# Attention with two banks for near scores, bias copies on ScalarE's queue, and recurrence norms on ScalarE

## What was changed

The near scores get two banks (`SA`) used in turn, the far scores one (`SB`); TensorE makes the near scores, and VectorE adds the band, one pair ahead. The turned result goes into the second half of the bank that held the result, so `OT` is gone. `exp_done` becomes `ea_done` and `eb_done`. At the start the bias copies go from SyncE's queue to ScalarE's, and the constants of buffers 2 and 3 are copied one batch later and waited for later. In the recurrence both normalizations go from VectorE to ScalarE, with a precomputed shift, and the addition to x goes to GpSimd.

```diff
         Sx = [sc.ps(f"Sx{i}", [P, 2 * S]) for i in range(2)]
-        Se = [sc.ps(f"Se{i}", [P, 2 * S]) for i in range(2)]
+        SA = [sc.ps(f"SA{i}", [P, 2 * S]) for i in range(2)]
+        SB = sc.ps("SB", [P, 2 * S])
         O = [sc.ps(f"O{i}", [P, 2 * S]) for i in range(2)]
-        OT = sc.ps("OT", [P, 2 * S])[:, 0:S]
+        OT = [O[i][:, S:2 * S] for i in range(2)]
...
+                def constants(k, sem):
+                    sp.wait_ge(s["k_cleared"], k + 1)
+                    sp.dma_start(Kp[k][MROW:MROW + 2], w["krows"][0:2]).then_inc(sem, 16)
+                    sp.dma_start(Kp[k][CROW:CROW + 6], w["krows"][2:8]).then_inc(sem, 16)
+                    sp.wait_ge(s["cleared"], k + 1)
                     sp.wait_ge(bias.crows_stored, NPART * 16)
-                    for k in range(BUF):
-                        sp.wait_ge(s["cleared"], k + 1)
-                        sp.wait_ge(s["k_cleared"], k + 1)
-                        sp.dma_start(Kp[k][MROW:MROW + 2], w["krows"][0:2]).then_inc(s["consts"], 16)
-                        sp.dma_start(Kp[k][CROW:CROW + 6], w["krows"][2:8]).then_inc(s["consts"], 16)
-                        sp.dma_start(Qp[k][CROW:CROW + 6], bias.crows).then_inc(s["consts"], 16)
-                    bias.place_band(sp)
+                    sp.dma_start(Qp[k][CROW:CROW + 6], bias.crows).then_inc(sem, 16)
...
-                        constants()
+                        bias.store(sp)
+                        constants(0, s["consts"])
+                        constants(1, s["consts"])
+                    if not causal and b == -2:
+                        constants(2, s["late_consts"])
+                        constants(3, s["late_consts"])
...
                             at = 2 * j % NP
                             wait(act, s["pv_done"], 16 * b + 2 * j + 2 - NP)
-                            if causal:
-                                wait(act, s["se_mm"], 16 * b + 2 * j + 1)
-                            else:
-                                wait(act, s["biased"], 8 * b + j + 1)
-                            nc.scalar.activation(probs[:, at:at + 2, 0:K0Q], pair(0, K0Q), ACT.Exp)\
-                                .then_inc(s["exp_done"], 1)
-                            wait(act, s["se_mm"], 16 * b + 2 * j + 2)
-                            nc.scalar.activation(probs[:, at:at + 2, K0Q:K0Q + K1Q], pair(1, K1Q), ACT.Exp)\
-                                .then_inc(s["exp_done"], 1)
+                            wait(act, s["sa_mm"] if causal else s["biased"], 8 * b + j + 1)
+                            nc.scalar.activation(probs[:, at:at + 2, 0:K0Q], pair(SA[j % 2], K0Q), ACT.Exp)\
+                                .then_inc(s["ea_done"], 1)
+                            wait(act, s["sb_mm"], 8 * b + j + 1)
+                            nc.scalar.activation(probs[:, at:at + 2, K0Q:K0Q + K1Q], pair(SB, K1Q), ACT.Exp)\
+                                .then_inc(s["eb_done"], 1)
...
                         thresholds()
+                        bias.place(act)
...
+                def add_band(b, j):
+                    v.wait_ge(s["sa_mm"], 8 * b + j + 1)
+                    near = pair(SA[j % 2], K0Q)[:, :, 0:BAND]
+                    nc.vector.tensor_tensor(near, near, band[:, 2 * j:2 * j + 2], ALU.add).then_inc(s["biased"], 1)
...
                         if c and not causal:
-                            v.wait_ge(s["se_mm"], 16 * b + 2 * j + 1)
-                            near = pair(0, K0Q)[:, :, 0:BAND]
-                            nc.vector.tensor_tensor(near, near, band[:, 2 * j:2 * j + 2], ALU.add)\
-                                .then_inc(s["biased"], 1)
+                            if j == 0:
+                                add_band(b, 0)
+                            if j < 7:
+                                add_band(b, j + 1)
...
-                def scores(b, k, j):
+                def scores_near(b, k, j):
                     Q, K, h0 = Qp[k], Kp[k], 2 * j
-                    wait(pe, s["exp_done"], 16 * b + 2 * j - 1)
+                    both = pair(SA[j % 2], K0Q)
+                    wait(pe, s["ea_done"], 8 * b + j - 1)
                     for u in range(2):
-                        last = nc.tensor.matmul(pair(0, K0Q)[:, u], K[:, h0 + u, 0:P], Q[:, h0 + u, :],
+                        last = nc.tensor.matmul(both[:, u], K[:, h0 + u, 0:P], Q[:, h0 + u, :],
                                                 start=(u == 0), stop=(u == 1 and not causal))
                     if causal:
-                        last = nc.tensor.matmul(pair(0, K0Q)[:, :, 0:P], identb[:],
+                        last = nc.tensor.matmul(both[:, :, 0:P], identb[:],
                                                 maskk[:].unsqueeze(1).to_broadcast([P, 2, P]), start=False, stop=True)
-                    last.then_inc(s["se_mm"], 1)
-                    wait(pe, s["exp_done"], 16 * b + 2 * j)
+                    last.then_inc(s["sa_mm"], 1)
+
+                def scores_far(b, k, j):
+                    Q, K, h0 = Qp[k], Kp[k], 2 * j
+                    both = pair(SB, K1Q)
+                    wait(pe, s["eb_done"], 8 * b + j)
...
                 def values(b, k, c):
 
                     wait(pe, s["o_ev"], 4 * b + c - 1)
-                    wait(pe, s["exp_done"], 16 * b + 4 * c + 4)
+                    wait(pe, s["cseq"], 3 * (4 * b + c - 1))
+                    wait(pe, s["ea_done"], 8 * b + 2 * c + 2)
+                    wait(pe, s["eb_done"], 8 * b + 2 * c + 2)
...
                 def turn(b, c):
                     wait(pe, s["o_ev"], 4 * b + c + 1)
-                    wait(pe, s["cseq"], 3 * (4 * b + c))
                     for t in range(TB):
-                        last = nc.tensor.transpose(OT[:, t * P:t * P + P], osb[c % 2][:, t * P:t * P + P], ident[:])
+                        last = nc.tensor.transpose(OT[c % 2][:, t * P:t * P + P], osb[c % 2][:, t * P:t * P + P], ident[:])
                     last.then_inc(s["ot_mm"], 1)
...
-                            scores(b, k, j)
+                            if j == 0:
+                                scores_near(b, k, 0)
+                            if j < 7:
+                                scores_near(b, k, j + 1)
+                            scores_far(b, k, j)
...
-                            pe.wait_ge(s["consts"], (BUF if causal else 3 * BUF) * 16)
+                            pe.wait_ge(s["consts"], (BUF if causal else 6) * 16)
                             if not causal:
                                 pe.wait_ge(bias.placed, 16)
+                        if not causal and b == 0 and j == LATE:
+                            pe.wait_ge(s["late_consts"], 6 * 16)
...
-    def place(self, sp):
+    def store(self, sp):
         NPART, N, lparts = self.NPART, self.N, self.lparts
         sp.wait_ge(self.seq, 5)
         sp.dma_start(self.lines.rearrange("i h n -> h i n"), lparts[:]).then_inc(self.stored, 16)
         for i in range(NPART):
             sp.dma_start(self.crows_by_part[:, i].rearrange("c h q -> h c q"),
                          lparts[:, i, 2 * N:3 * N].rearrange("h (c q) -> h c q", c=2)).then_inc(self.crows_stored, 16)
-        sp.wait_ge(self.stored, 16)
-
-        sp.dma_start(self.bmax[:], bass.AP(self.lines.tensor, N + S - self.BAND,
-                                           [[1, P], [3 * N, H], [1, self.BAND]])).then_inc(self.placed, 16)
-
-    def place_band(self, sp):
+
+    def place(self, eng):
         N = self.N
+        eng.wait_ge(self.stored, 16)
+
+        eng.dma_start(self.bmax[:], bass.AP(self.lines.tensor, N + S - self.BAND,
+                                            [[1, P], [3 * N, H], [1, self.BAND]])).then_inc(self.placed, 16)
         for i in range(self.NPART):
-            sp.dma_start(self.bexp[:, i], bass.AP(self.lines.tensor, i * H * 3 * N + S - P,
-                                                  [[1, P], [3 * N, H], [1, self.BAND]])).then_inc(self.band_placed, 16)
+            eng.dma_start(self.bexp[:, i], bass.AP(self.lines.tensor, i * H * 3 * N + S - P,
+                                                   [[1, P], [3 * N, H], [1, self.BAND]])).then_inc(self.band_placed, 16)
...
+                if on(0):
+                    wait(act, nmr_ready, g + 1)
+                    wait(act, yg_ready, 2 * g - 1)
+                    for t in range(G):
+                        nc.scalar.activation(yn[:, t], Y[k][:, t], ACT.Identity, bias=nmr[:, t:t + 1],
+                                             scale=root[:, t:t + 1]).then_inc(yn_ready, 1)
+                if on(3):
+                    b = g + 3
+                    wait(act, xn_used, b - 1)
+                    for t in range(G):
+                        at = b * G + t
+                        nc.scalar.activation(xn[b % 2][:, t], x[:, at], ACT.Identity, bias=shift[:, at:at + 1],
+                                             scale=res["rstd"][:, at:at + 1]).then_inc(xn_ready, 1)
+
```

(82 more changed lines are left out.)

7 lines of the change are left out of this document (2 added, 5 removed).

## The program it belongs to

```python
# first attention: scores plus a learned bias by relative position
q = (h @ Wq + bq).reshape(B, S, H, dh)     # k, v alike
scores = jnp.einsum('bqhd,bkhd->bhqk', q, k) / math.sqrt(dh)
attn = jax.nn.softmax(scores + bias[None], axis=-1)
context = jnp.einsum('bhqk,bkhd->bqhd', attn, v).reshape(B, S, D)
# second attention: the same with a causal mask and a projection
# recurrence, over the normalized x
z = jax.nn.sigmoid(x @ Wz + bz)
h_tilde = x @ Wh + bh
h[t] = (1 - z[t]) * h[t-1] + z[t] * h_tilde[t]
s = swish_beta * h
y = s * jax.nn.sigmoid(s)
out = (y - mean(y)) * rsqrt(var(y) + 1e-5) * gamma + beta
```

## The kernel as it stood

| what | before |
|---|---|
| time, median of 3 runs | 4296.08 us (4294.38 to 4300.59) |
| the profiled execution | 4291.76 us, span 4289.7 us |
| busy over the span | PE 82%, DVE 70%, ACT 44%, POOL 37% |
| 400 to 760 us, first attention | PE 326.81, DVE 291.20, ACT 194.60 of 360 us, granted clock 1.00 |
| 1000 to 1540 us, causal attention | PE 511.91, DVE 380.07, ACT 328.12 of 540 us, granted clock 1.00 |
| 4060 to 4180 us, recurrence | PE 67.15, DVE 117.50, ACT 31.73, POOL 45.65 of 120 us, granted clock 0.63 |
| first and last exponential of near scores | 78.1 and 1542.2 us |
| first and last of the 16 variance steps of the recurrence (L1251) | 4046.7 and 4188.7 us |

### Profiler output for the unedited kernel

The page is one execution under the profiler, slowest core; times in us unless marked ns, Lnnn a source line. Parts: engine busy times, 40 slices in busy tenths (PEclk is TensorE's granted clock), DMA queues, the critical chain, the costliest instruction groups (busy, mean ns, idle before and its releaser), DMA issues. The chain is left out here.

```text
span 4289.7 us, 60121 instructions
## 1 busy us (share of the span) xinstructions
PE 3517.0 (82%) x21245; PEld 2138.2 (50%) x21300; DVE 2998.2 (70%) x6467; ACT 1881.7 (44%) x3383; POOL 1574.8 (37%) x1050
## 2 busy tenths in 40 slices
PE   5899999878999972777558888888859999999757
PEld 3666665556777762444323333333326666666423
DVE  7888887556777746333259999999975666666695
ACT  2555555325666630222146666666632223222224
POOL 2211110442111100688747877787741000011132
PEclk9999999989999975899879999999989999999868
DMA  6333332004444440233322222222220000000001
GB/s 145 85 80 79 79 79 59 1 13 108 98 98 98 99 131 9 40 44 43 71 69 67 79 69 66 64 79 68 66 71 1 1 1 1 1 1 1 10 0 40
DMA packets 196474, 237.43 MB, mean 55 GB/s; under 512 B 37554, under 2 KB 148883, under 8 KB 185924
## 3 DMA queue, kind: packets, MB, share of 16 engines
q1 hardware_dynamic: 170516, 214.93, 19.0%
q0 software_dynamic: 22528, 17.32, 2.9%
q10 hardware_dynamic: 3136, 1.35, 0.1%
HBM read 176.83 MB, written 55.51 MB: 54 GB/s over the span
## 5 line engine op out<-in xcount | busy, mean ns | idle before, releaser
L568 DVE TENSOR_REDUCE a_Mx<-a_Sx 128x2 f32<-128x512 f32 (+1 forms) x1024 | 590.8, 617 | 232.4 <-PE a_Sx L620 135.3
L2141 POOL TENSOR_TENSOR a_inp<-a_dtu,a_Bs 128x1024 f32<-128x1024 f32 x256 | 604.7, 2383 | 94.7 <-DVE a_h L2305 93.4
L2305 DVE TENSOR_TENSOR_SCAN a_h<-a_dA,a_inp 128x1024 f32<-128x1024 f32 x256 | 584.3, 2282 | 5.3 <-ACT a_dA L2233 5.3
L2395 PE MATMUL a_Y<-a_hc,g_ident 128*128 128x512 f32 x1024 | 520.0, 633 | 8.1 <-DVE a_hc L2315 8.0
L413 ACT ACTIVATE a_Pr<-a_Se 128x512 f32<-128x512 f32 x512 | 305.1, 596 | 410.9 <-DVE a_Se L562 219.4
L344 POOL TENSOR_TENSOR a_rest<-a_qk,a_parts 128x512 f32<-128x512 f32 x64 | 75.2, 1175 | 987.5 <-ACT a_parts L396 987.5
L2233 ACT ACTIVATE a_dA<-a_dtA,a_A 128x512 f32<-128x512 f32 x512 | 331.4, 682 | 171.8 <-DVE a_h L2305 171.1
L1957 ACT ACTIVATE f_sg<-f_GB 128x512 f32<-128x512 f32 x272 | 162.4, 597 | 513.5 <-PE f_GB L2007 513.4
L617 PE MATMUL a_Sx<-att_Kp,att_Qp 96*128 96x256 bf16 (+1 forms) x2048 | 347.4, 262 | 48.9 <-DMA att_Qp<-a_crows 26.0
L1902 DVE TENSOR_TENSOR f_sg<-f_sg,f_UB 128x512 f32<-128x512 f32 x256 | 176.2, 688 | 283.1 <-PE f_CB L2014 256.1
L2040 PEld LDWEIGHTS f_OUT<-f_wd,f_hm 128*128 128x128 f32 x2176 | 286.2, 192 | 91.0 <-issue 81.9
(11 more groups left out here) (446 smaller groups left out, 7136.2 us busy)
## 6 DMA issues: line engine op xcount, KB each, us to landing
a_Bs<-a_brows SPq DMA_DIRECT2D x256, 256.0 KB, 3.2
att_Qp<-a_packing SPq DMA_DIRECT2D x192, 192.0 KB
att_Kp<-a_packing SPq DMA_DIRECT2D x192, 192.0 KB
a_packing<-a_parts SPq DMA_DIRECT2D x64, 384.0 KB
a_packing<-a_parts SPq DMA_DIRECT2D x64, 128.0 KB
g_x<-x SPq DMA_DIRECT2D x8, 512.0 KB, 7.3
f_sum<-g_x SPq DMA_DIRECT2D x1, 4096.0 KB, 13.2
f_w<-L_w SPq DMA_DIRECT2D x2, 2048.0 KB
```

The lines of the kernel that those rows point to most:

```text
L568: nc.vector.tensor_reduce(Mx[(k + 2 - (j < LATE)) % 2][:, t, 2 * jj:2 * jj + 2], Sx[t][:, 0:2 * wd].rearrange("p (h q) -> p h q", h=2), AX ...
L2141: nc.gpsimd.tensor_tensor(inp[n % Q][:], dtu[k][:], Bs[n % Q][:].unsqueeze(1).to_broadcast([P, CH, GT]), ALU.mult).then_inc(s["mulB"], 1)
L2305: nc.vector.tensor_tensor_scan(h[n % 2][:].rearrange("p c q -> p (c q)"), dA[m % 2][:].rearrange("p c q -> p (c q)"), inp[n % Q][:].rearra ...
L2395: nc.tensor.matmul(Y[c][:], ident[:], hc[n % Q][:, c], start=(n == 0), stop=(n == N - 1))\
```

## Timing with the edit

Faster: a run takes 2.4% less time than it did.

The changed kernel takes 4195.67 us (median of 4, 4193.78 to 4196.39) against 4295.59 us for the kernel before in the same comparison: ratio 0.9764, 95% interval 0.9752 to 0.9777, 99.9 us less. The forecast was 4236 us, in a range from 4200 to 4264.

The account below looks back on a forecast made before the run. The prediction took the first attention as bound by TensorE and VectorE waiting for each other, the causal attention by busy TensorE, the recurrence by VectorE. Savings of 35 + 5 + 8 + 12 = 60 us gave 4236 us, range 4200 to 4264.

Parts of the forecast that it names:

- four terms: Predicted savings: 35 us in the first attention, 5 in the causal attention, 8 at the start, 12 in the recurrence.
- The first attention: Waits of 17.3 us of 300 make 40 us over 256 pairs; counted as 35 us because maxima still bind VectorE.
- the ring: First attention: VectorE adds bias to the only near bank, ScalarE takes the exponential, then TensorE may refill; 2.73 us a pair.
- VectorE might pace the attention: Slower case: nothing won in attention, recurrence 10.5 us a group, bias band 10 us later; about 4322 us, chance of slower 0.03.
- The causal attention: TensorE already busy and no bias addition to wait for, so only 5 us to win.
- busy 95%: TensorE's busy share in the causal attention, given as a reason for counting only 5 us there.
- The turned results: In the attentions they change banks only; no gain was counted.
- The start: TensorE waited 26.0 us for the last of twelve constant copies; six are now needed, so 8 us won.
- The recurrence: VectorE bound it at about 9.5 us a group of 16; a new 8.7 us sequence saves 16 x 0.8, 12 us.
- 5.2 us a group: Recurrence work VectorE loses: 37.3 us of normalizing, 16.3 of second normalizing and 8.7 of addition in the stretch.
- The chain: Recurrence: statistics 0.9, gated result 0.7, sigmoids 1.4, four norms 0.3 each, three GpSimd passes 1.3 each; 8.1, with handovers 8.7 us.

## Looking back

### Why the prediction was wrong: the waits in the attention were read at the wrong place

The change makes the kernel 99.9 us faster (4295.59 to 4195.67 us), and the main cause is the order of work in the attentions: near scores and bias addition one pair ahead. With one near bank and the old order put back into the changed kernel, 78.2 of these microseconds were gone (4273.91 us). The forecast was 60 us. Its direction and its list of parts were right; of its four terms, three were too small and one too large, and most of the miss is the first attention's.

**The first attention: forecast 35 us, measured 70.** The mechanism was right: TensorE waited for exponentials that waited for the bias addition. The size was taken from the idle time before the near and far matmuls, 12.1 + 5.2 = 17.3 us of 300, and then cut a little because VectorE was near its limit. That was the step that failed. It made 0.16 us a pair of heads, 40 us over the 256 pairs, the most that could be won; 70 us were. A wait can disappear under the record of the matmul before it; the weight loads, which head each refill, waited 34.1 + 20.5 = 54.6 us for exponentials in the same 300 us. From 300 to 600 us these waits fell from 55.6 to 10.2 us. All idle time before these loads, with what the profile puts down to no releaser, fell from 35.3 + 24.5 = 59.8 us for 110 pairs to 18.4 + 13.9 = 32.3 us for 123, so from 0.54 to 0.26 us a pair. The pair fell from 2.73 to 2.44 us; 0.28 x 256 is 72 us. So the weight loads would have put the bound at 0.54 us a pair, and about half of that was won; they show where the wait is and how much it can be worth, not what a change wins. The Trainium skill (Perfetto Trace Analysis, § Identifying the Most-Contended Engine) says that the busy share of matmuls is a poor measure of how near TensorE is to its limit, because they are pipelined, and that of the weight loads a better one. The trace agrees on the matmuls: between 300 and 600 us they were busy 273.79 us before, which by that measure leaves room for under 10% more, and 11% more passed (2591 to 2868 matmuls) while their busy time rose by only 7% (to 292.39 us). The weight loads' busy time rose by 14% (184.86 to 210.21 us).

**"Two banks and the order one pair ahead take the addition out of the ring": true of the order, not of the bank alone.** With two banks but the old order the kernel took 4275.42 us, as with one bank. The far scores kept one bank, and the ring closed through it: addition, near exponential, far exponential, far refill; the far refill's wait rose from 20.5 to 36.7 us of 300 as the near refill's fell from 34.0 to 5.8. With TensorE ahead but VectorE's addition in its old place it took 4258.90 us: the scores were there, but the addition stood behind two reductions of 0.68 us each in VectorE's order, and ScalarE waited 127.7 of 300 us for it. Only when the addition, too, is ahead of those reductions does the first attention fall to 632.3 us. That VectorE might pace the attention, which the prediction held against its gain, did not come about: it went from 247.46 to 266.70 us busy of 300.

**The causal attention: forecast 5 us, measured 15.** Here there is no bias addition, and the gain came with TensorE's order alone: with the addition back in its old place these 14.5 us stayed, and with the old order they went, second bank or not. The argument "busy 95%" again went by matmul records. ScalarE's wait for near scores, which before were made just ahead of their use, fell from 82.0 to 29.8 us of 400.

**The turned results: forecast nothing, measured nothing** (4294.29 against 4293.94 us with them alone).

**The start: forecast 8 us, measured none.** The wait that was read, 26.0 us for the constants, did shrink, and the first maxima came 7.8 us earlier. The step that failed was to take that as the end of the start: the next thing needed, the bias band, had been hidden behind that wait. It now came 8.9 us after TensorE was ready for it, and the first exponential came at 79.6 us instead of 78.1. This is read from the two traces; no kernel changed the start alone.

**The recurrence: forecast 12 us, measured 16.7 with it alone in the kernel, 20 between the two traces.** That VectorE would be relieved and that a chain through several engines would then set the pace was right. The relief was smaller than the 5.2 us a group counted: VectorE's busy time a group went from 9.3 to 5.8 us, as the variance step, which stayed there, grew from 0.17 to 1.20 us. The chain was summed, with handovers, as 8.7 us a group: statistics of x, gated result, two sigmoids, four norms, three GpSimd passes. The step that failed is a link in it that the changed kernel does not have: the sigmoids wait for the gated result of the step before, not of the same step. With that link put in, the steps came 8.71 us apart, 13 in a row, and the kernel took 9 us more; without it the same 13 are 8.02 us on average, before the change 9.58. So the sum was right for the chain that it described, partly by luck in its parts: the four norms took 1.51 us against an estimated 1.2, the multiplication with gamma 1.63 against 1.3, and the handovers next to nothing against 0.6.

What bounds a step now was read from the trace and not tried. The steps take 7.31 to 8.59 us. Those of 7.31 us are one chain alone, from the end of one GpSimd addition to the next: the statistics of x, the gated result and the shift (`nmr`) on VectorE, ScalarE's norms of the result (1.51 us), and the three GpSimd passes, the last of which is the addition. In most others these norms began 0.2 to 0.9 us after the shift was there, because they stand behind the two sigmoids in ScalarE's order, and the sigmoids waited for their matmul (2.07 us in one step, 1.27 in the next, at a granted clock of 0.69 over the stretch). The multiplication with gamma took up to 2.04 us.

### What to carry to other kernels

Size a wait of TensorE at its weight loads, and not only at its matmuls: here the same waits read 17.3 us in one place and 54.6 in the other. Take all idle time before them, whatever it is put down to, and take it as a bound: with two banks and the old order the waits for exponentials fell by a fifth, the idle time by 3% (58.9 to 57.1 us of 300), and the time hardly at all. When a buffer is doubled, follow the ring through the next single buffer and through each engine's own program order; in the attention with the bias the second bank was worth at most 4 us until both TensorE's scores and VectorE's addition were moved ahead. When a chain is summed, check for each link which step's result it waits for, and leave the filling and emptying of the pipeline out of the mean. When a wait at the start is shortened, look at what was hidden behind it before counting the gain.

### What the runs showed of the hardware

VectorE's `TENSOR_SCALAR` operations from SBUF to SBUF were much slower while GpSimd was busy. Before the change, four norms of a group took 1.11 us with GpSimd idle and 3.13 us while it ran its passes:

```profile
...
4042.38 1.11 DVE L883 TENSOR_SCALAR a_xn<-g_x,g_mean,g_rstd 128x128 f32<-128x128 f32 x4
...
4107.84 3.13 DVE L883 TENSOR_SCALAR a_xn<-g_x,g_mean,g_rstd 128x128 f32<-128x128 f32 x4
...
```

The mean of one was 854 ns from 4060 to 4180 us and 342 ns from 400 to 700 us, where GpSimd was busy only 48 us of 300. They moved to ScalarE, but one small operation stayed, and it was caught: the variance step on 128 x 4 elements took 170 ns before and a median of 1196 ns after. In order of time in the changed kernel:

```profile
...
4024.03 1.26 POOL L1244 TENSOR_TENSOR a_yg<-a_yg,a_beta 128x512 f32<-128x512 f32 x1
4024.12 1.20 DVE L1281 TENSOR_SCALAR a_ve<-a_mv 128x4 f32<-128x4 f32 x1
...
```

It began 0.09 us after GpSimd's pass and ended 0.03 us after it. The Trainium skill (SBUF — State Buffer, § Who interferes with whom) says that VectorE in a mode with two ports and GpSimd lock a shared pair of ports for a whole instruction, and that the other then waits. The trace agrees with that in both kernels. In the changed kernel GpSimd was slower in its turn: where its multiplication with gamma (1.29 us before the change) began during VectorE's scan, as it did in 14 of the 16 groups, it ended 1.06 or 1.07 us after the scan's end, and so took 1.37 to 2.04 us; in the two others it took 1.26. How much of the recurrence's gain is the norms' relief was not measured by itself.
